# Graph convolution sums moved from fp32 products to split fp32r products, with the division done by logarithm and exponential

## The chip, the cores and the metric

The kernel is one program on one core of a Trainium2 chip. The metric is device time in microseconds (us). The kernel before took 1902.15 us, the median of three runs (1898.41 to 1904.29). All work is written by hand for five engines: TensorE (PE in the profile; its weight loads are PEld), VectorE (DVE), ScalarE (ACT), GpSimd (POOL) and SyncE (SP, which here issues DMAs). They run side by side and wait for one another through semaphores.

## The reference

A graph of 625 nodes with 512 features each and 20000 edges goes through eight layers in a row, each added to the node features x. Only the first, `L0_gnn`, is touched in what it computes. It is three convolutions in a row and a projection of their joined outputs:

```
m     = relu(x[src]) + 1e-7                 # a message per edge and feature
e     = exp(m*t - max over the edges into the same node)
denom = segment_sum(e, dst);  alpha = e / (denom[dst] + 1e-16)
agg   = segment_sum(alpha * m, dst)
h     = relu(layernorm((agg + x) @ w1 + b1)) @ w2 + b2
x1 = conv(x); x2 = x1 + relu(ln(conv(x1))); x3 = x2 + relu(ln(conv(x2)))
out = concat([x1, x2, x3]) @ cw + cb
```

The later layers are a gated mixture of experts, two attention layers on the same graph, another mixture, two relational convolutions, a top-2 mixture, an isomorphism layer (`x + A x`, two products) and a last mixture with low-rank experts.

## The kernel before, in words

A first part, `count_edges`, turns the edge list into a 625 x 625 matrix of edge counts, so that each sum over edges becomes a matrix product. The 625 nodes are five row tiles of 125. The transposed counts lie in SBUF as `CT` (125 x 5 x 626, fp32).

The part `convs` does the three convolutions. One shift for all nodes (the largest message times temperature, found by a small reduce, transpose and broadcast, `shift_vector`) takes the place of the maximum per node. For row tile m of a layer:

- POOL writes the message `M[m]` (`messages_pool`, L819), ACT its exponential into the left half of `EE[m]` (L975), DVE their product into the right half (L902).
- PE adds up `EE[s]` times `CT[s]` over the five source tiles s (`sums`, L1029). The output is transposed, features on partitions: four chunks c of 128 features, two halves h of 313 nodes, and two parts, denominators (part 0) and numerators (part 1). That is 16 PSUM banks' worth for 8 banks, so chunks 0 and 1 are summed first and chunks 2 and 3 follow, each of their four groups as soon as its bank was read.
- For each of the 8 half columns n = 2c + h, ACT copies the numerator out (L982), and DVE clamps the denominator (L910), takes its reciprocal (L913), multiplies (L916) and adds x (L919). The result is `hT`, the h of the reference before w1.
- PE then computes `up(m)` = h w1 (L61, `part_h_columns`). `up(0)` and `up(1)` wait for the first seven half columns, the others for all eight. Normalising, `down(m)` = hidden w2, and `share(m)`, the product with this layer's third of `cw`, follow.

After `share(4)` of one layer the sums of the next begin. Every order is as written in the code; there is no scheduler. A branch (`own_max_*`) that handles a very wide range of messages one node at a time is entered on a flag read from SBUF. With these inputs the three layers' features lie between -5.6 and 7.4 and the temperatures are 1, so the flag stays 0 before and after.

In layer 0, POOL also subtracts out the counts of relation 0 (L887), and SP stores total and relation counts to DRAM and then loads the bias rows into the same buffers (L604, `load_conv_rows`). PE, ACT and DVE wait for those rows with the layer's weights (`L.loaded`) ahead of `up(0)`.

Of the kernel before, what the change touches and what calls it, by code (L numbers as in the profile page):

```python
# [42 lines left out]
BIG = 1e30  # L43

# [47 lines left out]
def count_edges(nc, b, t, load_next):  # L92
# [44 lines left out]
    total = b.total  # L137
    mixed = b.W[1][:, STEPS * D:].rearrange("p (a n) -> p a n", a=STEPS)
# [5 lines left out]
    with nc.Block() as block:  # L144
# [27 lines left out]
        def _(dve):  # L172
# [86 lines left out]
            for c in range(CHUNKS):  # L259
# [29 lines left out]
                if c == 60:  # L289
                    dve.memset(b.ones[:, :], 1.0).then_inc(S["padding"], 1)  # L290
                    dve.memset(b.CT[:, :, NODES:], 0.0).then_inc(S["padding"], 1)
                    dve.memset(b.XT[:, :, NODES:], 0.0).then_inc(S["padding"], 1)
                    dve.memset(total[:, :, NODES:], 0.0).then_inc(S["padding"], 1)
# [28 lines left out]
            dve.tensor_copy(b.CT[:, 0:4, 4 * P:5 * P], PS[0:P, 4, 0:4 * P].rearrange("p (s n) -> p s n", s=4)  # L322
# [3 lines left out]
        def _(act):  # L326
# [31 lines left out]
            def columns_out(d):  # L358

                act.wait_ge(S["turned"], d + 1)  # L360
                act.activation(b.CT[:, 0:4, d * P:(d + 1) * P], PS[0:P, d, 0:4 * P].rearrange("p (s n) -> p s n", s=4),
# [46 lines left out]
            act.activation(b.CT[:, 4, 0:4 * P], PS[0:P, MIX_BANK, 0:4 * P], ACT.Copy).then_inc(S["ct_out"], 1)  # L408
            act.wait_ge(S["turned_low"], TILES)
            act.activation(b.CT[:, 4, 4 * P:5 * P], PS[0:P, COUNT_BANKS - 1, 0:P], ACT.Copy).then_inc(S["ct_out"], 1)  # L410
# [268 lines left out]
def convs(nc, b, t, stages, next_gate=None):  # L679


    LAYERS = len(stages)
    PS = b.psum
    M = b.sb("messages", [P, TILES, D])
    EE128 = b.sb("weights_and_weighted", [128, TILES, D2])
    EE = EE128[0:P, :, :]
    hT = b.sb("h_columns", [128, K, PADDED])
    H2T = b.sb("hidden_columns", [128, 2 * K, NODES])
    den = H2T[:, :, :].rearrange("p k n -> p (k n)")[:, 2 * K * NODES - PADDED:]
    cw = b.sb("cw", [128, K, D])  # L690
    ext = b.sb("extremes", [128, 8])
    corner = b.sb("extremes_on_diagonal", [2, 2])
    wide = b.nc.alloc_sbuf_tensor(f"{b.part}_wide", [P, LAYERS], I32)
    keep = b.sb("keep_shifted", [128, LAYERS])
    H1 = EE

    WIDE_RANGE = 60.0
    mT = hT[:, :, 0:NODES]
    row, no_edge = H2T[:, 0, :], H2T[:, 1, :]
    own_e = H2T[:, 2:2 + K, :]  # L700
    own = [H2T[:, 2 + K, n * K:(n + 1) * K] for n in range(3)]
# [4 lines left out]
        "messages": TILES, "ext": 4, "ext_tile": 3, "ext_turned": 1, "ext_all": 2, "ext_everywhere": 1, "shift": 2,  # L706
        "wide": 2, "weights": TILES, "weighted": TILES, "own_done": 1, "denominators": 2 * K, "numerators": 2 * K,
        "den": 2 * K, "inverse": 2 * K, "num": 2 * K, "agg": 2 * K, "h": 2 * K, "up": TILES, "up_out": TILES,
        "mid_nmr": TILES, "mid_norm": TILES, "mid_turned": TILES, "hidden": 2 * K * TILES, "down": TILES,
        "x_rows": TILES, "x_turned": TILES, "x_columns": TILES, "share": TILES, "share_out": TILES, "cw_in": 16}  # L710
    A = Semaphores(nc, f"{b.part}_all")

    class Layer:

        def __init__(self, layer):
# [12 lines left out]
            self.keep = keep[:, layer:layer + 1]  # L728
# [13 lines left out]
    def half(h):  # L742
        return slice(h * HALF, (h + 1) * HALF)
# [24 lines left out]
    def own_max_vector(dve, L):  # L768
# [5 lines left out]
        with dve.If(flag):  # L774
            if L.before:
                dve.wait_ge(*L.before.at("share", TILES))
            dve.tensor_scalar(mT, b.XT[:, :, 0:NODES], 0.0, 1e-7, ALU.max, ALU.add).then_inc(S["own_messages"], 1)
# [69 lines left out]
    def shift_vector(dve, L):  # L847
# [3 lines left out]
        dve.tensor_scalar(ext[:, 4:5], PS[:, 7, 257:258], -WIDE_RANGE, None, ALU.add).then_inc(A["shift"], 1)  # L851
        dve.wait_ge(*L.at("shift", 2))

# [2006 lines left out]
```

## Time and profile before

| | |
|---|---|
| median of the runs | 1902.15 us |
| the profiled execution: its own time, its span | 1903.63 us, 1901.9 us |
| granted TensorE clock, mean over the span | 0.945 of full speed |
| PE, PEld busy | 1730.4 us (91%), 1188.2 us (62%) |
| DVE, ACT, POOL busy | 910.9 us (48%), 471.9 us (25%), 268.1 us (14%) |
| `convs`, sums of layer 0, 1, 2 begin | 324.52, 473.48, 611.56 us |

A timeline row reads: start, length, engine, line of the code, operation, output<-inputs, shape, count, and in brackets how long the engine had been idle and what released it. Rows that follow each other closely are merged (x160). Each fp32 matmul leaves two records, so 80 matmuls stand as x160; an fp32r matmul leaves one. `art_weights_and_weighted` is `EE`, `part_hidden_columns` in L910 and L913 is the denominator's scratch.

### The profile page before, as it was taken

How to read it: one execution, taken by the hardware profiler on the slowest of the kernel's cores; microseconds unless marked ns; L12 is line 12 of the kernel's file. 1: busy time of each engine (PE TensorE's matmuls, PEld its weight loads, DVE VectorE, ACT ScalarE, POOL GpSimd, SP SyncE). 2: the span in 40 equal slices, each digit the busy share in tenths (PEclk: the TensorE clock that was granted, in tenths of full speed). 3: DMA queues.
4: the chain of work that ended last, by engine and by line, in shares of the span. 5: the costliest groups of instructions: out<-in, count | busy, mean ns of one | idle time of the engine just before them, and what ended most of it. 6: DMA issues, size and time to landing. Idle time of an engine off the chain costs nothing. (4 is left out here: it accounts for less than half of the span.)

```text
span 1901.9 us, 21787 instructions
## 1 busy us (share of the span) xinstructions
PE 1730.4 (91%) x8779; PEld 1188.2 (62%) x8779; DVE 910.9 (48%) x1968; ACT 471.9 (25%) x819; POOL 268.1 (14%) x190
## 2 busy tenths in 40 slices
PE   6999997899999999998889689858999999998897
PEld 4766675544644645786866477647786556645784
DVE  6765477542646645564253425364741112367411
ACT  0221014041041041222264226422211111111320
POOL 0000002101001000232242124311210000212130
PEclk9999998999999999998999799968998989989899
DMA  4577656420301200422000200002204010102100
GB/s 165 217 274 278 254 222 253 151 84 2 137 1 34 78 0 1 159 69 98 8 2 1 89 1 1 1 1 67 94 1 138 0 56 0 51 0 94 54 36 27
DMA packets 43739, 152.21 MB, mean 80 GB/s; under 512 B 5720, under 2 KB 9104, under 8 KB 38530
## 3 DMA queue, kind: packets, MB, share of 16 engines
q1 hardware_dynamic: 42190, 149.22, 21.8%
q10 hardware_dynamic: 1448, 1.59, 0.2%
q8 instruction: 70, 1.15, 0.2%
q14 instruction: 31, 0.25, 0.0%
HBM read 140.30 MB, written 10.50 MB: 79 GB/s over the span
## 5 line engine op out<-in xcount | busy, mean ns | idle before, releaser
L434 PE MATMUL PS<-hot_src,hot_dst 125*125 125x447 bf16 (+4 forms) x1600 | 223.8, 299 | 18.8 <-DVE hot_src L265 18.8
L434 PEld LDWEIGHTS PS<-hot_src,hot_dst 125*125 125x125 bf16 x1600 | 184.2, 137 | 72.9 <-DVE hot_src L265 19.6
L61 PE MATMUL PS<-part_w_high,part_x_high 128*128 128x512 f32 (+1 forms) x392 | 149.3, 381 | 4.3 <-DVE all_X L1227 2.3
L61 PE MATMUL PS<-part_w_low,part_x_high 128*128 128x512 f32 (+1 forms) x392 | 147.6, 376 | 0.0
L61 PE MATMUL PS<-part_w_high,part_x_low 128*128 128x512 f32 (+1 forms) x392 | 146.7, 374 | 0.0
L1308 POOL TENSOR_TENSOR part_w_low<-all_W,part_w_high 128x2048 fp32r<-128x2048 f32 x19 | 89.9, 4732 | 356.6 <-ACT part_w_high L1303 356.6
L1029 PE MATMUL PS<-all_CT,art_weights_and_weighted 125*128 125x313 f32 x480 | 129.6, 432 | 1.1 <-ACT art_weights_and_weighted L975 1.1
L61 PE MATMUL PS<-all_W,part_h_columns 128*125 128x512 f32 x240 | 106.7, 600 | 11.3 <-DMA all_V<-in_L_gnn_cb 8.4
L1029 PEld LDWEIGHTS PS<-all_CT,art_weights_and_weighted 125*128 125x128 f32 x480 | 92.1, 192 | 38.5 <-issue 2.6
L819 POOL TENSOR_SCALAR part_messages<-all_XN 125x512 f32<-125x512 f32 x15 | 28.7, 1919 | 561.0 <-POOLq L2770 319.2
L61 PE MATMUL PS<-all_W,part_hidden_columns 128*125 128x512 f32 x240 | 105.0, 592 | 0.0
L263 DVE TENSOR_SCALAR hot_dst<-iota,ids 125x625 bf16<-125x625 f16 x160 | 61.0, 381 | 67.7 <-PE PS L434 67.6
L61 PEld LDWEIGHTS PS<-part_w_high,part_x_high 128*128 128x128 f32 x392 | 75.0, 191 | 19.4 <-issue 3.2
L61 PEld LDWEIGHTS PS<-all_W,part_h_columns 128*125 128x125 f32 x240 | 44.6, 190 | 65.9 <-issue 57.0
L61 PE MATMUL PS<-relation_counts,part_gated 125*128 125x313 f32 x320 | 84.6, 426 | 0.0
L61 PEld LDWEIGHTS PS<-part_w_high,part_x_low 128*128 128x128 f32 x392 | 75.1, 191 | 14.2
L61 PEld LDWEIGHTS PS<-part_w_low,part_x_high 128*128 128x128 f32 x392 | 75.1, 191 | 13.0
L61 PEld LDWEIGHTS PS<-all_W,part_hidden_columns 128*125 128x125 f32 x240 | 44.1, 188 | 52.2 <-issue 52.2
L61 PEld LDWEIGHTS PS<-relation_counts,part_gated 125*128 125x128 f32 x320 | 60.5, 189 | 24.5 <-issue 1.0
L265 DVE TENSOR_SCALAR hot_src<-iota,ids 125x625 bf16<-125x625 f16 x160 | 70.3, 439 | 0.0
L426 PE MATMUL PS<-all_W,mixer 120*32 120x512 f32 x512 | 62.3, 608 | 8.4 <-DMA all_W<-in_basis 4.3
L2068 PE MATMUL PS<-all_W,part_gathered_columns 128*125 128x512 f32 x160 | 69.3, 592 | 0.0
(386 smaller groups left out, 2883.3 us busy)
## 6 DMA issues: line engine op xcount, KB each, us to landing
all_W<-in_basis SPq DMA_DIRECT2D x32, 2048.0 KB, 8.4
all_W<-in_L_gnn_mw SPq DMA_DIRECT2D x6, 2048.0 KB, 12.2
all_W<-in_L_ffn_W_exp SPq DMA_DIRECT2D x8, 1024.0 KB, 5.4
all_W<-in_L_ffn_experts SPq DMA_DIRECT2D x8, 1024.0 KB, 5.4
all_W<-in_lora_fc SPq DMA_DIRECT2D x8, 1024.0 KB, 10.1
mixed_dram<-all_W SPq DMA_DIRECT2D x2, 2048.0 KB, 15.8
all_W<-mixed_dram SPq DMA_DIRECT2D x2, 2048.0 KB, 9.6
relations_dram<-all_V SPq DMA_DIRECT2D x2, 1691.9 KB
```

The lines of the kernel that those rows point to most:

```text
L61: last = pe.matmul(out, lhsT, rhs, start=(n == 0), stop=(n == len(pairs) - 1))
L263: dve.tensor_scalar(hot_dst[:, slot, :], iota[:, :], ids[:, 1, c:c + 1], None, ALU.is_equal).then_inc(S["hot_ready"], 1)
L265: dve.tensor_scalar(hot_src[:, slot, :], iota[:, :], ids[:, 0, c:c + 1], ids[:, 2, c:c + 1], ALU.is_equal, ALU.mult).then_inc(S["hot_ready ...
L426: last = pe.matmul(PS[32 * c:32 * c + 32, MIX_BANK, :], mixer[:, layer, jj * 32:(jj + 1) * 32], ring[h % 2][0:MIX, (2 * c + j) * D:(2 * c ...
L434: return pe.matmul(PS[0:P, bank, at:at + end - first], hot_dst[:, slot, m * P:(m + 1) * P], hot_src[:, slot, first:end], start=(c == first ...
L819: pool.tensor_scalar(M[:, m, :], b.XN[:, m, :], 0.0, 1e-7, ALU.max, ALU.add).then_inc(A["messages"], 1)
L1029: last = pe.matmul(PS[:, sum_place(c, part, h), 0:HALF], EE[:, s, at:at + 128], b.CT[:, s, half(h)], start=(s == 0), stop=(s == TILES - 1))
L1308: pool.tensor_tensor(self.w[1][:, e % 2, :], W[:, (e % 4) * K * D:(e % 4 + 1) * K * D], self.w[0][:, e % 2, :].bitcast(F32), ALU.subtract) ...
L2068: last = pe.matmul(PS[0:P, m, :], tile_of(yT, a, m), mixed[:, a, :], start=False, stop=(a == STEPS - 1), skip_group_check=True)
```

## The change

In `convs`:

- Counts are kept as fp32r (`edges`), copied once from `CT`. A count is a small whole number and loses nothing. The exponentials e and the products e*m are each split in an fp32r high term and an fp32r remainder, and both are multiplied with the counts: 160 fp32r matmuls a layer instead of 80 in fp32. [...]
- Per row tile, ACT now does the exponential (L1076, in a ring of four buffers), the high term of e (L1081) and that of e*m (L1083); DVE the product (L984) and the low term of e (L986); POOL the low term of e*m (L951).
- The division: ACT takes the logarithm of the denominator (L1096) and the exponential of its negative (L1098), DVE corrects it with one Newton step and multiplies by the numerator, straight from PSUM (two SCALAR_TENSOR_TENSOR), and POOL multiplies the two and adds x (L964, L967).
- The third of `cw` is loaded later, as it shares the buffer `late` with the counts and the ratios. `M` lies in the hidden columns' buffer, so POOL writes it after the last `down` of the layer before.
- In layer 0, DVE writes the first two messages, and finds the largest count (L894 and what follows); a node pair with 4096 edges or more would set the flag of the branch. ACT waits for the store of the counts to DRAM before it writes over them. PE and ACT no longer wait for the bias rows; DVE does.

`CT` is freed after `convs` and loaded from DRAM again in `ffn_top2`, for the isomorphism layer. The stores of counts from 125 partitions are issued in two parts of 112 and 13.

```diff
+LATE = 4 * 314 + K * D
+ROW_PARTS = (slice(0, 112), slice(112, P))
...
-    def messages_pool(pool, L):
-        for m in range(TILES):
-            if L.before:
-                pool.wait_ge(*L.before.at("x_rows", m + 1))
-            pool.tensor_scalar(M[:, m, :], b.XN[:, m, :], 0.0, 1e-7, ALU.max, ALU.add).then_inc(A["messages"], 1)
+    def most_rows_vector(dve):
+        for m in range(TILES):
+            dve.tensor_reduce(most[:, m:m + 1], b.late[0:P, m * PADDED:(m + 1) * PADDED], AX.X, ALU.max).then_inc(A["most"], 1)
...
         @block.sync
...
+                    for rows in ROW_PARTS:
+                        sp.dma_start(b.edges_dram[rows, :], b.late[rows, 0:TILES * PADDED]).then_inc(S["edges_stored"], 16)
                     sp.wait_ge(S["first_counts"], len(PIECES))
...
+                        for rows in ROW_PARTS:
+                            sp.dma_start(b.relations_dram[n, rows], c[rows]).then_inc(b.relations_stored, 16)
+                    sp.wait_ge(b.relations_stored, 64)
...
         @block.gpsimd
...
+                for m in range(TILES):
+                    pool.wait_ge(*L.at("weighted_high", m + 1))
+                    pool.tensor_tensor(low[1][0:P, m, :], M[:, m, :], high[0:P, m, D:].bitcast(F32), ALU.subtract
+                                       ).then_inc(A["weighted_low"], 1)
                 if L.layer == 0:
                     for m, first, end, k, at in PIECES:
                         pool.tensor_tensor(b.first_counts[:, k, at:at + end - first], b.total[:, m, first:end],
...
+                for n in range(2 * K):
+                    c, h = divmod(n, 2)
+                    pool.wait_ge(*L.at("refined", n + 1))
+                    pool.tensor_tensor(hT[:, c, half(h)], hT[:, c, half(h)], ratio[n % 4][:, 0:width(h)], ALU.mult
+                                       ).then_inc(A["agg"], 1)
+                    pool.wait_ge(*L.at("agg", n + 1))
+                    pool.tensor_tensor(hT[:, c, half(h)], hT[:, c, half(h)], b.XT[:, c, half(h)], ALU.add
+                                       ).then_inc(A["h"], 1)
...
         @block.vector
...
-                    dve.tensor_tensor(EE[:, m, D:], EE[:, m, 0:D], M[:, m, :], ALU.mult).then_inc(A["weighted"], 1)
+                    dve.tensor_tensor(M[:, m, :], e_ring[m % E_RING], M[:, m, :], ALU.mult).then_inc(A["weighted"], 1)
+                    dve.wait_ge(*L.at("weights_high", m + 1))
+                    dve.tensor_tensor(low[0][0:P, m, :], e_ring[m % E_RING], high[0:P, m, 0:D].bitcast(F32), ALU.subtract
+                                      ).then_inc(A["weights_low"], 1)
...
-                    dve.reciprocal(den[:, half(h)], den[:, half(h)]).then_inc(A["inverse"], 1)
...
+                    dve.wait_ge(*L.at("ratio", n + 1))
+                    dve.scalar_tensor_tensor(x, PS[:, sum_place(c, 0, h), 0:w], -1.0, ratio[n % 4][:, 0:w], ALU.mult, ALU.mult
+                                             ).then_inc(A["residue"], 1)
+                    dve.wait_ge(*L.at("residue", n + 1))
+                    dve.wait_ge(*L.at("numerators", n + 1))
+                    dve.scalar_tensor_tensor(x, x, 2.0, PS[:, sum_place(c, 1, h), 0:w], ALU.add, ALU.mult
+                                             ).then_inc(A["refined"], 1)
+                if layer == 0:
+                    dve.wait_ge(S["rows_in"], 16 * 3)
...
         @block.scalar
...
-                    act.wait_ge(*L.at("numerators", n + 1))
-                    act.activation(hT[:, c, half(h)], PS[:, sum_place(c, 1, h), 0:HALF], ACT.Copy).then_inc(A["num"], 1)
+                    r = ratio[n % 4][:, 0:width(h)]
+                    act.wait_ge(*L.at("denominators", n + 1))
+                    if n >= 4:
+                        act.wait_ge(*L.at("agg", n - 3))
+                    act.activation(r, PS[:, sum_place(c, 0, h), 0:width(h)], ACT.Ln, bias=tiny[:, :]).then_inc(A["log"], 1)
+                    act.wait_ge(*L.at("log", n + 1))
+                    act.activation(r, r, ACT.Exp, bias=L.keep, scale=-1.0).then_inc(A["ratio"], 1)
...
         @block.tensor
...
                 for c in range(2, K):
                     for h in range(2):
-                        pe.wait_ge(*L.at("den", 2 * (c - 2) + h + 1))
-                        pe.wait_ge(*L.at("num", 2 * (c - 2) + h + 1))
+                        pe.wait_ge(*L.at("refined", 2 * (c - 2) + h + 1))
                         for part in range(2):
                             for s in range(TILES):
-                                sums(c, part, s, h)
+                                for n in range(2):
+                                    sums(c, part, s, h, n)
```

How the built program's instructions stand around three places follows. First ScalarE of the program before, between the sums and the layer normalisation (the copies of the eight numerators, and then the square roots):

```order
L982 ACTIVATE part_h_columns<-PS 128x313 x8
L569 ACT_TABLE_LOAD
L569 ACTIVATE all_root<-all_var 125x1
L995 ACTIVATE part_weights_and_weighted<-part_weights_and_weighted,all_nmr,all_rstd 125x1024
L569 ACTIVATE all_root<-all_var 125x1
```

The same place on ScalarE of the changed program, for the first two of the eight half columns (`late` holds the ratios):

```order
L1096 ACT_TABLE_LOAD
L1096 ACTIVATE late<-PS,part_tiny 128x314
L1098 ACT_TABLE_LOAD
L1098 ACTIVATE late<-late,part_keep_shifted 128x314
L1096 ACT_TABLE_LOAD
L1096 ACTIVATE late<-PS,part_tiny 128x312
L1098 ACT_TABLE_LOAD
L1098 ACTIVATE late<-late,part_keep_shifted 128x312
```

Eight copies have become eight times a logarithm and an exponential, with a table load ahead of each: 16 loads a layer. In the whole program there are 67 table loads where there were 19.

ScalarE of the changed program at the start of layer 1 (`part_h_columns` is the ring of exponentials, `part_hidden_columns` the messages); before, there was one load and one row, the exponential x5:

```order
L1076 ACT_TABLE_LOAD
L1076 ACTIVATE part_h_columns<-part_hidden_columns,part_extremes,all_temperatures 125x512
L1081 ACTIVATE part_terms_high<-part_h_columns 125x512
L1083 ACTIVATE part_terms_high<-part_hidden_columns 125x512
L1076 ACTIVATE part_h_columns<-part_hidden_columns,part_extremes,all_temperatures 125x512
```

Between two exponentials there now stand two copies, of which the second reads what VectorE made of the first exponential.

GpSimd of the program before, from the end of the relation counts of layer 0 on:

```order
L887 TENSOR_TENSOR all_V<-all_W,all_V 125x145
L887 TENSOR_TENSOR all_V<-all_W,all_V 125x330
L887 TENSOR_TENSOR all_V<-all_W,all_V 125x295
L819 TENSOR_SCALAR part_messages<-all_XN 125x512 x10
L857 UNCONDITIONAL_BRANCH
```

The same place on GpSimd of the changed program:

```order
L955 TENSOR_TENSOR all_V<-all_W,all_V 125x330
L955 TENSOR_TENSOR all_V<-all_W,all_V 125x295
L964 TENSOR_TENSOR part_h_columns<-part_h_columns,late 128x314
L967 TENSOR_TENSOR part_h_columns<-part_h_columns,all_XT 128x314
L964 TENSOR_TENSOR part_h_columns<-part_h_columns,late 128x312
L967 TENSOR_TENSOR part_h_columns<-part_h_columns,all_XT 128x312
```

The last two steps of each half column are now behind the ten subtractions of the relation counts.

## Rows read from the trace of the kernel before

**Rows 1.** Timeline, TensorE: sums and start of `up`, layers 0 and 1.

```profile
324.52 44.88 PE L1029 MATMUL PS<-all_CT,art_weights_and_weighted 125*128 125x313 f32 x160 [1.10 <-ACT art_weights_and_weighted L975]
377.76 15.43 PE L61 MATMUL PS<-all_W,part_h_columns 128*125 128x512 f32 x32 [8.36 <-DMA all_V<-in_L_gnn_cb]
...
473.48 42.34 PE L1029 MATMUL PS<-all_CT,art_weights_and_weighted 125*128 125x313 f32 x160
517.32 13.97 PE L61 MATMUL PS<-all_W,part_h_columns 128*125 128x512 f32 x32 [1.50 <-DVE part_h_columns L919]
```

**Rows 2.** Timeline, VectorE: start of layer 1, reciprocal chain, seventh half column in layer 0.

```profile
473.68 0.69 DVE L963 TENSOR_TENSOR all_X<-PS,all_X 125x512 f32<-125x512 f32 x1 [1.91 <-PE PS L61]
491.10 0.48 DVE L910 TENSOR_SCALAR part_hidden_columns<-PS 128x313 f32<-128x313 f32 x1 [13.72 <-PE PS L1029]
494.81 0.48 DVE L910 TENSOR_SCALAR part_hidden_columns<-PS 128x313 f32<-128x313 f32 x1
...
370.20 0.55 DVE L919 SCALAR_TENSOR_TENSOR part_h_columns<-part_h_columns,part_keep_shifted,all_XT 128x313 f32<-128x313 f32 x1
```

**Rows 3.** Chain that ended last: 48 fp32r matmuls 314 wide in a row.

```profile
1836.84 6.93 PE PS L61 x48
```

**Rows 4.** ScalarE by line and shape: busy us, mean ns, idle before.

```profile
L975 ACT ACT_TABLE_LOAD x3 | 3.8, 1283 | 5.5 <-POOL part_messages L819 5.4
L982 ACT ACTIVATE part_h_columns<-PS 128x313 f32<-128x313 f32 x24 | 10.4, 432 | 113.7 <-PE PS L1029 113.7
L1801 ACT ACTIVATE part_q_columns<-PS,part_bq_scaled 128x628 f32<-128x628 f32 x8 | 6.3, 786 | 30.0 <-PE PS L1859 30.0
L1812 ACT ACTIVATE part_scores<-part_scores,part_minus_max 125x626 f32<-125x626 f32 x56 | 45.3, 810 | 72.2 <-DVE part_minus_max L1740 72.2
L1257 ACT ACTIVATE part_w_high<-all_W 128x512 fp32r<-128x512 f32 x12 | 7.4, 617 | 11.0 <-PEq L2770 11.0
L569 ACT ACTIVATE all_root<-all_var 125x1 f32<-125x1 f32 x70 | 14.2, 204 | 209.7 <-DVE all_var L558 209.6
```

**Rows 5.** Timeline, ScalarE: an ACTIVATE and the table load behind it.

```profile
465.51 0.59 ACT L1005 ACTIVATE all_XT<-PS 128x500 f32<-128x500 f32 x1 [6.71 <-PE PS L1094]
466.12 1.28 ACT L975 ACT_TABLE_LOAD   x1
```

**Rows 6.** VectorE and GpSimd by line and shape.

```profile
L902 DVE TENSOR_TENSOR art_weights_and_weighted<-art_weights_and_weighted,part_messages 125x512 f32<-125x512 f32 x15 | 9.6, 685 | 4.0 <-ACT art_weights_and_weighted L975 3.9
L2190 POOL TENSOR_TENSOR all_X<-all_X,part_y 125x512 f32<-125x512 f32 x5 | 6.3, 1269 | 33.9 <-ACT part_y L2322 33.9
L887 POOL TENSOR_TENSOR all_V<-all_W,all_V 125x325 f32<-125x325 f32 x1 | 0.9, 866 | 0.0
```

**Rows 7.** Timeline: VectorE beside a GpSimd TENSOR_TENSOR, two SBUF inputs, then one.

```profile
889.80 2.37 POOL L1690 TENSOR_TENSOR part_w_low<-all_W,part_w_high 128x1024 fp32r<-128x1024 f32 x1 [28.69 <-ACT part_w_high L1791]
890.37 2.46 DVE L1293 TENSOR_TENSOR part_x_low<-all_XT,part_x_high 128x625 fp32r<-128x625 f32 x1 [1.43 <-ACT part_x_high L1285]
...
1738.95 4.96 POOL L1308 TENSOR_TENSOR part_w_low<-all_W,part_w_high 128x2048 fp32r<-128x2048 f32 x1
1739.46 0.80 DVE L2445 TENSOR_TENSOR part_h_columns<-PS,all_XT 128x626 f32<-128x626 f32 x1
```

**Rows 8.** VectorE's read of the flag: min/median/max ns.

```profile
L773 DVEq TENSOR_LOAD <-part_wide x3: 304/317/1506, 330.7 to 612.4; - x3
```

**Rows 9.** Stretches: engines' busy time (count), then clock, DMA share, GB/s.

```profile
515.80:520.00 4.20, 2.70 (x8) 1.26 (x8) 3.92 (x6) 0.43 (x1) 0.00 (x0) 1.00 0.02 4
...
345.00:350.00 5.00, 5.00 (x20) 3.60 (x19) 4.79 (x6) 1.73 (x4) 0.00 (x0) 1.00 0.32 136
375.00:380.00 5.00, 2.23 (x3) 1.16 (x4) 0.00 (x0) 0.00 (x0) 0.00 (x0) 0.50 1.01 324
```

**Rows 10.** SyncE's DMA queue: its waits, us in total, times, longest.

```profile
SPq L604 <- DMA relations_dram<-all_V: 31.6, 1, 31.6
SPq L2159 <- PEq L2159: 82.7, 1, 82.7
```

More of the change, by code:

```diff
@@ L693, in convs @@
     wide = b.nc.alloc_sbuf_tensor(f"{b.part}_wide", [P, LAYERS], I32)
+    gone = b.sb("shifted_gone", [128, LAYERS])
     keep = b.sb("keep_shifted", [128, LAYERS])
-    H1 = EE
-    WIDE_RANGE = 60.0
+    tiny = b.sb("tiny", [128, 1])
+    most = b.sb("most_edges", [P, TILES + 2])
+    big = b.sb("too_many_edges", [128, 1])
+    EXACT = 4096.0
+    WIDE_RANGE = 32.0
+    TINY = 1e-19
+    NOTHING = -1e5
     mT = hT[:, :, 0:NODES]
-    row, no_edge = H2T[:, 0, :], H2T[:, 1, :]
-    own_e = H2T[:, 2:2 + K, :]
-    own = [H2T[:, 2 + K, n * K:(n + 1) * K] for n in range(3)]
+    row, no_edge = (V[:, COUNT_BANKS * WIDE:COUNT_BANKS * WIDE + NODES] for V in b.V)
+    own_e = b.late[:, 0:K * NODES].rearrange("p (k n) -> p k n", k=K)
+    own_steps = b.sb("own_steps", [128, 3 * K])
+    own = [own_steps[:, n * K:(n + 1) * K] for n in range(3)]
     row_counts = b.counts_dram[:, :].rearrange("p (m n) -> m p n", m=TILES)
     PER_LAYER = {
[L706 to L710, printed above, removed]
+        "ext": 4, "ext_tile": 3, "ext_turned": 1, "ext_all": 2, "ext_everywhere": 1, "shift": 2, "wide": 2, "keep": 1,
+        "weights": TILES, "weights_high": TILES, "weights_low": TILES, "weighted": TILES, "weighted_high": TILES,
+        "weighted_low": TILES, "own_done": 1, "denominators": 2 * K, "numerators": 2 * K, "log": 2 * K, "ratio": 2 * K,
+        "residue": 2 * K, "refined": 2 * K, "agg": 2 * K, "h": 2 * K, "up": TILES, "up_out": TILES, "mid_nmr": TILES,
+        "mid_norm": TILES, "mid_turned": TILES, "hidden": 2 * K * TILES, "down": TILES, "x_rows": TILES,
+        "x_turned": TILES, "x_columns": TILES, "share": TILES, "share_out": TILES, "cw_in": 16}
     A = Semaphores(nc, f"{b.part}_all")
@@ L1038, in _ @@
                         pe.wait_ge(*L.before.at("share_out", TILES - 1))
[L1039 to L1042 removed]
+                    if s == 1 and layer == 0:
+                        pe.wait_ge(A["most"], TILES + 2)
+                        pe.transpose(PS[0:2, 7, EDGES_AT:EDGES_AT + P], most[:, TILES:], b.ident[0:P, 0:P]
+                                     ).then_inc(A["most_turned"], 1)
@@ new lines, in _ @@
+                    if s == 3 and layer == 0:
+                        pe.wait_ge(A["most_all"], 2)
+                        pe.matmul(PS[:, 7, EDGES_AT + 126:EDGES_AT + 128], b.ones[0:2, :], corner[:, :], start=True, stop=True
+                                  ).then_inc(A["most_everywhere"], 1)
+                    for n in range(2):
+                        pe.wait_ge(*L.at(TERMS[0][n], s + 1))
+                        for c in range(2):
+                            for h in range(2):
+                                sums(c, 0, s, h, n)
@@ L2772, in run @@
             part(nc, b, t, *args)
-    run(count_edges, lambda sp: load_conv(sp, b, t, 0, loaded[0], 0, with_rows=False))
-    run(convs, [own(n) for n in range(3)], gate_of(3, 9))
+    with nc.sbuf_tensor("late", [128, LATE], F32) as b.late:
+        run(count_edges, lambda sp: load_part(0, sp))
+        run(convs, [own(n) for n in range(3)], gate_of(3, 9))
     with nc.sbuf_tensor("log_counts", [P, TILES, PADDED], F32) as C, nc.sbuf_tensor("edged", [P, TILES], F32) as edged:
```

213 lines of the change are left out of this document (145 added, 68 removed).

## Prediction

> **What bounds the kernel now.** The page says TensorE is busy 91% of the span, so I read the profile for what TensorE does in the three sums and what it waits for behind them. On its timeline [rows 1] the sums of layer 1 start at 473.48, run 42.34 us without a gap, and `up(0)` starts at 517.32, 1.50 us late, released by VectorE's last step of the seventh half column. Layer 2 repeats this within 0.1 us. So in layers 1 and 2 one stretch of 43.8 us from sums to `up` is bound by TensorE, with VectorE just behind: its cycle per half column is 494.81 - 491.10 = 3.71 us [rows 2], most of it the reciprocal. Layer 0 differs: the sums end at 369.4, VectorE's seventh half column is done at 370.20 + 0.55 = 370.75 [rows 2], but `up(0)` starts at 377.76, 8.36 us late, and what released it is a DMA of the bias rows [rows 1]. SyncE had waited 31.6 us for the store of the relation counts ahead of it [rows 10], which ran at 136 GB/s with a third of the DMA engines busy [rows 9].
>
> **The sums themselves.** 80 fp32 products in 42.34 us are 0.529 us each. fp32r products 314 wide follow one another in 6.93/48 = 0.144 us [rows 3], so the 160 new ones need 23.1 us. Taken alone that frees 19 us per layer. The question is who is late instead.
>
> **Feeding the sums, layer 1.** TensorE's 16 products of a row tile take 16 x 0.144 = 2.3 us. The tile's terms come from a ring of three engines. VectorE's last `share_out` ends at 473.68 + 0.69 = 474.37 [rows 2]; only then does it make e*m (0.69 [rows 6], to 475.09). ScalarE rounds it (0.62 [rows 4], to 475.74), and GpSimd subtracts: 512 columns of TENSOR_TENSOR, 1.27 us [rows 6]. The next e*m has two SBUF inputs. Such an operation beside a GpSimd TENSOR_TENSOR [rows 7], started at 890.37, took 2.46 us, to 0.66 us after GpSimd's end at 892.17, where one of the same size with an input in PSUM takes 0.80 in the middle of a GpSimd operation. I take it that it waits: the cycle is 0.62 + 1.27 + 0.69 + three hops of 0.03 = 2.67 us. Without that wait it would be an exponential (0.72 for 512 columns by the row for 626, [rows 4]), e*m and a copy, 2.1, and TensorE's 2.3 would bound. Four cycles: the fifth tile is rounded at 486.4, its low term of e done at 486.5, and the first denominators are complete near 487.0 (0.14 for the hop to TensorE and some 0.3 for the matmul). The read of the flag (0.3 us [rows 8]) is hidden by this.
>
> **The division.** The order on ScalarE has a table load ahead of every logarithm and every exponential, so the cost per half column is two loads of 1.283 [rows 4], a logarithm from PSUM, an exponential from SBUF and four gaps of 0.02. For the logarithm the nearest rows are the plain copy of 313 columns, 0.43, and one with a bias column, 0.786 for 628, which at 0.85 ns a column is 0.52 for 314 [rows 4]; I take 0.52. The exponential with bias is 0.81 for 626, so 0.55. Sum: 2.57 + 0.52 + 0.55 + 0.08 = 3.72 us, bounds 3.55 and 3.90. That is what VectorE's reciprocal cycle cost (3.71): **the table loads take the place of the reciprocal**. They hide behind nothing, since a load sits in ScalarE's own queue. TensorE's 20 products for a half column (2.9 us) and VectorE's two steps are shorter, so ScalarE runs without a pause: seven half columns end at 487.0 + 26.0 = 513.0. Behind the seventh come VectorE's two steps (2 x 0.55, as its L919 [rows 2], and two hops, 1.15), GpSimd's two (0.86 for 325 columns [rows 6], so 2 x 0.84 for 314 and two hops, 1.8; a PSUM input keeps VectorE out of GpSimd's way) and the hop to TensorE: `up(0)` at 516.1, 1.2 us earlier than before.
>
> TensorE will by then have been idle since about 506 (fourth half column refined at 487.0 + 4 x 3.72 + 1.15 = 503.0, then 2.9), where before it waited 1.5 us and kept the full clock [rows 9]. In layer 0 it waited 8.36 us, the granted clock there is 0.50, that is 1.2 GHz, and the first 32 products of `up` took 15.43 instead of 13.97 us [rows 1, 9]. So 1.46 us are to be paid in layers 1 and 2: each ends 0.3 us slower than before.
>
> **Layer 0.** VectorE writes two messages first (2 x 0.55 and a memset, 1.15), so the shift, which one exponential ahead of the first sum at 324.52 [rows 1] was there near 323.6, comes near 324.7; then five reductions over 626 counts (0.80 each by the cost per column of its 0.69 for 512) and two small ones, to 329.3. e*m of tile 0 is there at 330.0, rounded at 330.65, the fifth at 341.4. The first read of a flag took 1.5 us [rows 8], so ScalarE starts dividing near 342.8, when TensorE, cold at first, also has the denominators. Seven half columns: 368.8; `up(0)` at 371.9. GpSimd does the ten relation subtractions (3125 columns at 0.866/325 us [rows 6], 8.3 us) ahead of its first half column, to 351.2, and catches up, as it needs 1.7 of each 3.72 us. `up(0)` no longer waits for the bias rows; VectorE needs them when `up(0)` ends, at 371.9 + 15.43/2 = 379.6. The relation counts leave at 351.3; in parts of 112 rows they should use all DMA engines (324 GB/s where the share is 1.01 [rows 9]), so 3.4 MB take 11 us, and the rows are in by about 372. **Gain 377.76 - 371.9 = 5.9 us**, clock as before.
>
> **The rest.** The store of the counts (1.5 MB from 320 on) has 20 us before ScalarE needs it gone. `cw` is asked for after the division has begun and needed 70 us later. In `ffn_top2` SyncE has 82.7 us in hand [rows 10] against 4 to 11 us for 1.5 MB. I cost these at nothing; without cover the last would be 11 us at most.
>
> **Sum.** -5.9 + 0.3 + 0.3 = -5.3 us. On the profiled execution (1903.63, of which the span is 1901.9) that is 1898.3; on the median of the runs, 1.5 lower, 1896.9. I say 1897.
>
> **Rivals.**
> 1. *VectorE and GpSimd run side by side while splitting* (the wait of [rows 7] not met, as the two instructions rarely overlap). TensorE's 2.3 bounds a tile: 1.4 us less per layer, 1892.7. The chain is tight, so I give it 15%.
> 2. *The loads cost more than their row.* An ACTIVATE of one column takes 0.204 us [rows 4], nearly all pipeline; if each of the 14 loads waited for that to empty, +2.8 us per layer, 1905. Against it [rows 5]: the load starts at 466.12, 0.02 after the ACTIVATE's end. 7%. The Trainium skill, in ScalarE: Activation LUTs, section What ACT_TABLE_LOAD costs, adds a drain of some 1.38 us to each switch; by that figure the estimate would be 19 us more per layer and near 1955. Rows 5 show no such time.
> 3. *One table serves both functions.* Then a half column costs ScalarE 1.1 us, TensorE's 11.6 us for four groups bound, `up(0)` comes at 501 in layer 1 (-16 us) and the sum is about -55: 1847. The same page, section Table sets, says that a set with both exp and ln exists and needs one load; the order of this program has 48 loads more than before, so it is not used. 3%.
> 4. *TensorE falls to 1.2 GHz within the sums*, as it now waits between tiles. A product takes 314/1.2 GHz = 0.262 us, the 65 from the low term of tile 0 (475.8) to the first denominators 17.0, to 492.8 instead of 487.0: 5.8 us later in each of layers 1 and 2, 1908.5, slower than before. It decides from the first gap (1.7 us, waiting for the low term of tile 0); 1.50 us before `up` did not do it [rows 9]. 8%.
> 5. *The bias rows still come late in layer 0.* If the relation store takes its old 31.6 us from 351.3, the rows land near 391 and VectorE stops TensorE for 11 us: 1908. 10%.
>
> The flag's branch opens at a range of 32 instead of 60; the features reach 7.4, so it stays shut (under 1%).
>
> **Numbers.** The forecast itself has 55%: 7 x 3 half columns at +-0.15 us is +-3, the cycle's hops another +-1, so its own range is 1892 to 1901. A difference of 0.3% (5.7 us) is what can be told from none; the bound lies at 1896.4, just under the forecast. Faster by more: 0.25 of the forecast's 0.55, rivals 1 and 3, 0.43. Slower by more (over 1907.9): rival 4, half of 5, the unforeseen, 0.15. Within: 0.42. The range takes in rivals 1, 2 and 5: 1887 to 1909.
>
> **What would show it.** 16 loads of 1.28 us per layer back to back with ACTIVATEs, ScalarE's cycle at 3.7 us; sums of layer 1 over by about 507 and `up(0)` at 516 at a clock of 0.5; VectorE's e*m taking about 1.2 us or starting late from tile 1 on; in layer 0 `up(0)` near 372. Wrong would be: fewer loads, a gap behind each, fp32r products at 0.26 us within the sums, or VectorE waiting for a DMA at `up_out(0)`.

## The result and the profile after

| | median of the runs | range | ratio, 95% interval |
|---|---|---|---|
| before | 1901.8 us (19 runs) | 1897.25 to 1905.87 | |
| changed | 1893.25 us (19 runs) | 1890.03 to 1899.26 | 0.996 (0.9951 to 0.9969) |

The changed kernel is 8.5 us faster; 1897 was forecast. Its profiled execution took 1891.85 us, span 1890.1, granted clock 0.937. PE is busy 1686.7 us, DVE 870.5, ACT 571.0 (471.9 before), POOL 323.6 (268.1).

TensorE in the changed kernel, first layer 1 from its first sums to `up`, then `up(0)` of layers 0 and 2. Columns as in [rows 1]; half columns are now 314 and 312 wide:

```profile
463.64 1.14 PE L1146 MATMUL PS<-part_edges,part_terms_high 125*128 125x314 f32 x4
466.18 0.86 PE L1146 MATMUL PS<-part_edges,part_weights_low 125*128 125x314 f32 x4 [1.41 <-DVE part_weights_low L986]
...
481.82 0.63 PE L1146 MATMUL PS<-part_edges,part_terms_high 125*128 125x314 f32 x1 [2.40 <-DVE part_h_columns L1006]
...
505.90 15.49 PE L63 MATMUL PS<-all_W,part_h_columns 128*125 128x512 f32 x32 [9.83 <-POOL part_h_columns L967]
...
367.10 16.61 PE L63 MATMUL PS<-all_W,part_h_columns 128*125 128x512 f32 x32 [9.81 <-POOL part_h_columns L967]
...
643.54 16.64 PE L63 MATMUL PS<-all_W,part_h_columns 128*125 128x512 f32 x32 [9.82 <-POOL part_h_columns L967]
```

From sums to `up(0)` layer 1 takes 505.90 - 463.64 = 42.26 us, where [rows 1] gave 43.84. The last 9.8 us of it TensorE waits. ScalarE in the same place:

```profile
477.05 1.28 ACT L1096 ACT_TABLE_LOAD   x1 [0.50 <-PE PS L1146]
478.34 0.52 ACT L1096 ACTIVATE late<-PS,part_tiny 128x314 f32<-128x314 f32 x1
478.89 1.28 ACT L1098 ACT_TABLE_LOAD   x1
480.18 0.56 ACT L1098 ACTIVATE late<-late,part_keep_shifted 128x314 f32<-128x314 f32 x1
480.75 1.28 ACT L1096 ACT_TABLE_LOAD   x1
```

The cycle is 480.75 - 477.05 = 3.70 us, of which 2.57 are loads, and the next load follows at once. The granted clock (the column ahead of the last two), in the chunks and before `up(0)`:

```profile
480.00:485.00 5.00, 3.17 (x12) 3.18 (x13) 1.46 (x4) 4.91 (x7) 1.71 (x2) 0.67 0.23 88
485.00:490.00 5.00, 5.00 (x35) 4.81 (x34) 1.43 (x3) 4.92 (x6) 2.46 (x3) 0.99 0.00 0
...
500.00:505.00 5.00, 0.00 (x0) 0.00 (x0) 1.27 (x3) 4.91 (x7) 2.52 (x4) 0.50 0.00 0
```

SyncE's wait for the relation counts in layer 0 fell from the 31.6 us of [rows 10] to:

```profile
SPq L607 <- DMA relations_dram<-all_V: 11.0, 1, 11.0
```

Where the time went, by the starts of GpSimd's first message (320.26 before, 317.72 after), of the sums and of `up(0)`. The last three columns are runs described below:

| stretch, us | before | changed | rows only | split store | neither |
|---|---|---|---|---|---|
| layer 0, first message to `up(0)` | 57.5 | 49.4 | 50.9 | 51.1 | 63.7 |
| `up(0)` to sums of layer 1 | 95.7 | 96.5 | 94.3 | 94.3 | 96.3 |
| sums to `up(0)`, layer 1 | 43.8 | 42.3 | 43.8 | 43.8 | 42.3 |
| `up(0)` to sums of layer 2 | 94.2 | 95.4 | 94.2 | 94.3 | 95.3 |
| sums to `up(0)`, layer 2 | 43.8 | 42.3 | 43.8 | 43.8 | 42.3 |
| first 32 products of `up`, layer 2 | 14.0 | 16.6 | 14.0 | 14.0 | 16.6 |
| sum | 349.1 | 342.5 | 341.0 | 341.3 | 356.5 |

Layers 1 and 2 gain 1.6 us each up to `up(0)` and give it back in `up` and behind. The whole gain stands in layer 0: -8.1 us up to `up(0)`, +0.8 behind it. The two profiled executions differ by 11.8 us, 6.6 of them here. Another 2.5 stand ahead of the first message, in unchanged code: over the 14 profiles of this case that start lies anywhere between 317.72 and 321.60, so it tells nothing. The last 2.6 lie behind the convolutions, where the profiles of before, "rows only" and "split store", the same code there, take 1232.5, 1227.5 and 1231.0 us.

### The profile page after: what moved, and what is told of

The parts are those of the page before. It is cut to its first block and busy times, and to the rows that moved or that the text cites. A ratio compares the mean times of both kernels' runs of the same rounds, so it can differ in the third digit from the quotient of the medians.

```text
span 1890.1 us, 21967 instructions
## 1 busy us (share of the span) xinstructions
PE 1686.7 (89%) x8782; PEld 1174.5 (62%) x8782; DVE 870.5 (46%) x1951; ACT 571.0 (30%) x926; POOL 323.6 (17%) x251
## 3 DMA queue, kind: packets, MB, share of 16 engines
q8 instruction: 70, 1.15, 0.2%
## 5 line engine op out<-in xcount | busy, mean ns | idle before, releaser
L437 PEld LDWEIGHTS PS<-hot_src,hot_dst 125*125 125x125 bf16 x1600 | 184.3, 137 | 71.8 <-DVE hot_src L268 20.5
L63 PE MATMUL PS<-all_W,part_h_columns 128*125 128x512 f32 x240 | 112.0, 624 | 29.5 <-POOL part_h_columns L967 29.5
L848 POOL TENSOR_SCALAR part_hidden_columns<-all_XN 125x512 f32<-125x512 f32 x13 | 25.2, 1965 | 463.2 <-POOLq L2913 316.6
L63 PEld LDWEIGHTS PS<-part_w_high,part_x_low 128*128 128x128 f32 x392 | 75.0, 191 | 14.2
L572 ACT ACTIVATE all_root<-all_var 125x1 f32<-125x1 f32 x70 | 14.3, 204 | 208.4 <-DVE all_var L561 208.4
L1146 PE MATMUL PS<-part_edges,part_terms_high 125*128 125x314 f32 (+1 forms) x240 | 65.4, 334 | 12.6 <-DVE part_h_columns L1006 8.3
```

Of the source, the lines that this page charges most:

```text
L63: last = pe.matmul(out, lhsT, rhs, start=(n == 0), stop=(n == len(pairs) - 1))
L437: return pe.matmul(PS[0:P, bank, at:at + end - first], hot_dst[:, slot, m * P:(m + 1) * P], hot_src[:, slot, first:end], start=(c == first ...
L572: act.activation(b.root[:, m:m + 1], b.var[:, m:m + 1], ACT.Sqrt).then_inc(S[tag + "_root"], 1)
L848: return engine.tensor_scalar(M[:, m, :], b.XN[:, m, :], 0.0, 1e-7, ALU.max, ALU.add)
L1146: last = pe.matmul(PS[:, sum_place(c, part, h), 0:width(h)], terms[:, c * 128:(c + 1) * 128], edges[:, s, half(h)], start=(s == 0 and n == ...
```

## Experiments on layer 0

**Rows only.** The kernel before; the bias rows get their own semaphore, and VectorE alone waits for it:

```diff
-                    load_conv_rows(sp, b, t, L.slot, L.loaded, L.layer)
+                    load_conv_rows(sp, b, t, L.slot, S["rows_in"], L.layer)
...
+                if layer == 0:
+                    dve.wait_ge(S["rows_in"], 16 * 3)
                 dve.wait_ge(L.loaded, L.loads)
```

> The kernel before with one edit: in layer 0 the bias rows have a semaphore of their own, and VectorE alone waits for them, ahead of its first use; TensorE and ScalarE no longer do. Sums and division are as before. My theory, that nearly all the gain of the change came from this wait: VectorE's seventh half column was done at 370.75 and up(0) began at 377.76, so up(0) comes 6.9 us earlier, while the rows land as VectorE first needs them (378): 1902 - 6.9 = 1895, ratio 0.9964. Rival, that the whole change is needed for the gain since VectorE then waits for the same rows in its place: ratio 0.999 to 1.000.

Measured: 1892.6 us, ratio 0.9955 (0.9941 to 0.9968). TensorE's timeline, layer 0:

```profile
371.40 13.97 PE L61 MATMUL PS<-all_W,part_h_columns 128*125 128x512 f32 x32 [1.48 <-DVE part_h_columns L919]
```

`up(0)` comes 6.6 us sooner, and as TensorE waits 1.5 us instead of 8.4 its clock stays up: 13.97 against the 15.43 of [rows 1], which my expectation had left out. One moved wait in the old kernel gives as much as the whole change.

**Wait back.** The changed kernel, with TensorE and ScalarE waiting for the rows again (the same lines the other way).

> The changed kernel with one edit taken back: in layer 0 TensorE and ScalarE wait again for the bias rows with the layer's weights, as before the change. Sums and division are the new ones. My theory, that the gain is the wait's: the rows land near 372 to 373, up(0) starts there instead of at 367.1, which costs 5.5 us and some more of a cold clock: 1893 + 6 = 1899, ratio 0.9985. Rival, that the new division and sums bring a gain of their own in layer 0: 1893, ratio 0.996, since up_out would have waited for the same rows.

Measured: 1895.7 us, ratio 0.9964 (0.9951 to 0.9978). Most of the gain stays; my theory of the wait missed. TensorE's timeline, layer 0:

```profile
371.38 16.22 PE L63 MATMUL PS<-all_W,part_h_columns 128*125 128x512 f32 x32 [10.64 <-DMA all_V<-in_L_gnn_cb]
```

The rows release `up(0)`, but 50.8 us after the first message of that execution (320.59), where ScalarE's chain needs 49.4. They now hold `up(0)` back by 1.4 us, where it was 6.6 in the kernel before (57.5 - 50.9), and that is a second edit's work.

**Split store.** The kernel before, with the store of each relation's counts in two parts:

```diff
-                        sp.dma_start(b.relations_dram[n], c).then_inc(b.relations_stored, 16)
-                    sp.wait_ge(b.relations_stored, 32)
+                        for rows in ROW_PARTS:
+                            sp.dma_start(b.relations_dram[n, rows], c[rows]).then_inc(b.relations_stored, 16)
+                    sp.wait_ge(b.relations_stored, 64)
```

> The kernel before with one edit: the two stores of the relation counts are issued in parts of 112 and 13 partitions, as in the changed kernel. The waits for the bias rows, the sums and the division are as before. My theory after the last runs, that either of two edits is enough for layer 0's gain: the stores take 11 to 12 us instead of 31.6, the rows land near 357 instead of 377.7, up(0) is released by VectorE at 371.4 and at the full clock: 6.4 + 1.5 us less, 1901.8 - 7.9 = 1894, ratio 0.9958. Rival, that the parts are quick only because other transfers are out of their way in the changed kernel: the rows still land after 370 and the ratio is 0.998 or above.

Measured: 1892.9 us, ratio 0.9957 (0.9943 to 0.997). `up(0)` at 371.35, 13.97 long, released by VectorE. SyncE's wait and a stretch during the store (the last three columns are clock, DMA share, GB/s):

```profile
SPq L605 <- DMA relations_dram<-all_V: 9.9, 1, 9.9
```

```profile
340.00:350.00 10.00, 10.00 (x40) 7.18 (x39) 4.67 (x6) 1.73 (x4) 0.00 (x0) 1.00 0.96 309
```

Against 0.32 and 136 GB/s in [rows 9]: 125 partitions in one piece keep a third of the DMA engines busy, 112 and 13 nearly all. (The Trainium skill, DMA: Bandwidth & Descriptors, section Why a DMA increments its semaphore by 16 and not by 1, has the number of engines as the largest divisor of the partition count up to 16. That makes 5 of 16 for 125 and 16 for 112, and both shares agree.) So in the old kernel either edit alone removes layer 0's wait. Both together were not run in it; I expect no more from them, as in each run alone VectorE, and not the rows, already releases `up(0)`.

**Neither.** The changed kernel with both taken back. What is left of the change is its computation.

> The changed kernel with both transport edits of layer 0 taken back: the relation counts are stored in one piece each, and TensorE and ScalarE wait for the bias rows. What is left of the change are the new sums, the new division and the copies of the counts. My theory, that this remainder costs time by itself: GpSimd's counts are done 29.2 us after the layer begins instead of 17.9, the store takes its old 32 and the rows 7, so up(0) starts 68.4 us after the layer begins instead of 57.6 and 1.2 us colder; layers 1 and 2 together lose 0.7. 1901.8 + 12.7 = 1914.5, ratio 1.0067. Rival, that the new sums and division are worth something in layer 0 whatever the rows do: ratio 1.000 or below.

Measured: 1908.35 us, ratio 1.0041 (1.0027 to 1.0055). TensorE's timeline, layer 0:

```profile
385.33 16.43 PE L63 MATMUL PS<-all_W,part_h_columns 128*125 128x512 f32 x32 [23.50 <-DMA all_V<-in_L_gnn_cb]
```

SyncE's wait for the store:

```profile
SPq L607 <- DMA relations_dram<-all_V: 27.3, 1, 27.3
```

GpSimd now finishes the counts later, since it makes the low terms first, and the rows follow: SyncE issues the store 29.2 us after the first message, where it was 17.8 (the store took 27.3 us, not the 32 I had set, so 63.7 instead of 68.4). Without the two transport edits the change makes the kernel slower by 7.7 us; with them it gains 8.5.

That is not what the new sums and division cost by themselves. Of the 7.4 us by which this column of the table is longer, 6.2 are the later rows of layer 0, 0.6 stand behind its `up(0)`, and 0.5 in layers 1 and 2. And where the rows are not late, the rewrite is worth nothing that the times can tell: 1893.25 us with it, 1892.6 and 1892.9 without it ("rows only", "split store"); in the table it is 1.2 to 1.5 us longer.

## Experiments on the division and the terms

**No loads.** `ACT.Ln` in L1096 becomes `ACT.Identity`.

> The changed kernel with the logarithm of each half column replaced by a plain biased copy (Identity), which needs no table of its own, so 48 table loads go and nothing else moves; the layer's quotient is not what the reference asks. My theory, that the loads bound the division: ScalarE's step falls from 3.71 to about 1.13 us, TensorE's 80 products of chunks 2 and 3 (11.5 us) bound instead, and up(0) of layers 1 and 2 starts 27 us after the sums began instead of 42.3. With TensorE kept from a long idle stretch its up shortens by another 1.5 to 2.7 us. In layer 0 the bias rows land near 372 and hold the gain to about 9 us. Sum: 1893 - 2 x 17 - 9 = 1850. Rival, that the chain behind ScalarE (two steps on VectorE, two on GpSimd) is the bound and the loads only fill its waits: up(0) moves by less than 3 us a layer, 1885 or more.

Measured: 1852.45 us, ratio 0.9743 (0.9728 to 0.9758). TensorE's timeline, layer 1:

```profile
484.51 13.97 PE L63 MATMUL PS<-all_W,part_h_columns 128*125 128x512 f32 x32 [0.48 <-POOL part_h_columns L967]
```

27.9 us after its sums began (456.61), where before the change it was 43.8. The table loads are what kept most of TensorE's 19 us a layer from being gained. In layer 0 `up(0)` came only 8.1 us sooner (41.2 after the first message), and not because of the bias rows, as I had expected. GpSimd released it, with its counts ahead of its part of the division; from 340.78 on it works without a pause. GpSimd and TensorE, layer 0:

```profile
340.78 8.01 POOL L955 TENSOR_TENSOR all_V<-all_W,all_V 125x447 f32<-125x447 f32 x10
348.72 0.89 POOL L964 TENSOR_TENSOR part_h_columns<-part_h_columns,late 128x314 f32<-128x314 f32 x1
...
360.79 15.65 PE L63 MATMUL PS<-all_W,part_h_columns 128*125 128x512 f32 x32 [5.78 <-POOL part_h_columns L967]
```

**Batched.** Logarithms and exponentials in groups:

```diff
+    BATCHES = ((0, 1, 2, 3), (4, 5, 6), (7,))
...
+                for batch in BATCHES:
+                    for n in batch:
...                     # ACT.Ln
+                    for n in batch:
...                     # ACT.Exp
```

> The changed kernel with the division in three groups of half columns (0 to 3, 4 to 6, 7): all logarithms of a group, then all exponentials, so 6 table loads a layer instead of 16. Same result. My theory: up(0) comes 13.4 us (first denominators) plus about 20.4 us after the start of the sums instead of 42.3 in layers 1 and 2, TensorE idles 2 instead of 9.8 us, and with the warm clock each of these layers ends 10 us sooner; layer 0 as well, up to the bias rows at 372: 1893 - 31 = 1862. Rival: the first refined half column now comes later (four logarithms ahead of it, 1.6 us) and TensorE starts chunks 2 and 3 later, so that the gain is eaten: 1885 or more.

Measured: 1879.17 us, ratio 0.9877 (0.9862 to 0.9893), half of what I expected. Layer 1, TensorE, ScalarE, GpSimd:

```profile
480.03 0.63 PE L1150 MATMUL PS<-part_edges,part_terms_high 125*128 125x314 f32 x1 [3.63 <-DVE part_h_columns L1007]
...
490.16 0.53 ACT L1097 ACTIVATE late<-PS,part_tiny 128x314 f32<-128x314 f32 x1 [2.36 <-PE PS L1150]
...
493.67 0.86 POOL L965 TENSOR_TENSOR part_h_columns<-part_h_columns,late 128x314 f32<-128x314 f32 x1 [6.71 <-DVE part_h_columns L1007]
...
498.95 15.66 PE L63 MATMUL PS<-all_W,part_h_columns 128*125 128x512 f32 x32 [4.51 <-POOL part_h_columns L968]
```

`up(0)` came 24.9 us after the first denominators (474.02) instead of 20.4. The estimate had left out two things. TensorE had waited 3.63 us and took up chunk 2 at half clock: 21 products stand 0.26 us apart instead of 0.144 (480.45 to 485.93), so the last logarithm of the second group comes 2.4 us later. And it had counted one half column of GpSimd behind the seventh, where three now arrive together: 493.67 to 498.8, 5.1 us.

**Reciprocal.** The new sums, the division on VectorE. ScalarE has no part, and GpSimd only adds x:

```diff
+                    dve.tensor_scalar(r, PS[:, sum_place(c, 0, h), 0:w], 1e-37, None, ALU.max)
+                    dve.reciprocal(r, r)
+                    dve.tensor_tensor(x, r, PS[:, sum_place(c, 1, h), 0:w], ALU.mult)
```

> The changed kernel with the new sums but a division on VectorE: clamp the denominator from PSUM (0.48), reciprocal (2.11), multiply by the numerator straight from PSUM (0.48), and GpSimd only adds x. No logarithm, no Newton step, ScalarE has no part in it. My theory: a cycle of 3.2 us against ScalarE's 3.71, and one GpSimd step less behind the seventh: up(0) 5.5 us earlier in each layer, 1893 - 16.5 = 1877. So the half of the change that moved the division would have cost time. Rival, that it would be the same bound again (as the forecast has it, 3.72 took the place of 3.71): within 3 us of 1893.

Measured: 1880.94 us, ratio 0.988 (0.986 to 0.9899). VectorE's timeline, layer 1:

```profile
472.80 0.48 DVE L1002 TENSOR_SCALAR late<-PS 128x314 f32<-128x314 f32 x1 [0.52 <-PE PS L1133]
473.32 2.12 DVE L1004 RECIPROCAL late<-late 128x314 f32<-128x314 f32 x1
475.47 0.48 DVE L1007 TENSOR_TENSOR part_h_columns<-late,PS 128x314 f32<-128x314 f32 x1
475.87 0.47 DVE L1002 TENSOR_SCALAR late<-PS 128x312 f32<-128x312 f32 x1
```

A cycle of 3.07 us, and from sums to `up(0)` 35.9 us (495.34 - 459.43) instead of 42.3. The logarithm division is dearer than the reciprocal that it replaced, once GpSimd does the reciprocal's addition (0.55 us of VectorE's old cycle): 12 us of the kernel. (This division, and the direct one in the last three runs, leaves out the factor that the branch for wide ranges would need; its flag is 0 here.)

**Warm.** 60 products without use behind chunk 3:

```diff
+                pe.wait_ge(*L.at("refined", 5))
+                for _ in range(60):
+                    pe.matmul(PS[:, 2, 0:EVEN_HALF], high[0:P, 0, 0:128], edges[:, 0, 0:EVEN_HALF], start=True, stop=True)
```

> The changed kernel with 60 products without use (fp32r, 314 wide, into a PSUM bank that is free) on TensorE behind chunk 3, to fill the 9.8 us in which it waits for the seventh half column. Each layer's up then starts at the full clock. My theory: the 32 products of up take 13.97 us in each layer instead of 16.61, 15.49 and 16.64, and up(0) itself starts when it did: 1893 - 6.8 = 1886.5. Rival, with the price of a cold start as the prediction had it (1.46 us for each of layers 1 and 2, none paid back in layer 0): 1890.

Measured: 1886.87 us, ratio 0.9926 (0.9912 to 0.994), 6.4 less than the changed kernel. TensorE's timeline, layer 1:

```profile
495.91 8.94 PE L1203 MATMUL PS<-part_edges,part_terms_high 125*128 125x314 f32 x60 [0.52 <-DVE part_h_columns L1006]
505.18 13.97 PE L63 MATMUL PS<-all_W,part_h_columns 128*125 128x512 f32 x32 [0.34 <-POOL part_h_columns L967]
```

The 32 products took 13.97 us in all three layers, from the same starts in layers 1 and 2 (42.3 after the sums) and from one 0.7 us later in layer 0. The idle stretch's price is the whole excess of 2.64, 1.52 and 2.67 us.

**Low on vector.** `weighted_low` moved from GpSimd (L951) to VectorE, behind L986.

> The changed kernel with the low term of e*m computed by VectorE instead of GpSimd, so that no GpSimd operation with two SBUF inputs runs while the terms are made. My theory, that VectorE's e*m stood behind GpSimd's subtraction (1.02 us in the mean instead of 0.68): the wait goes, a tile costs three VectorE steps of 0.68 and TensorE's 2.3 us bound it, so the division starts about 1.2 us earlier in a layer: 1893 - 3.6 = 1889.5. Rival, that there is no such wait and the two ran at half speed for another reason: e*m keeps its 1.0 us, VectorE becomes the bound with 2.7 us a tile, and the time is 1893 or above.

Measured: 1895.39 us, ratio 0.9968 (0.9955 to 0.9981); no gain. First the changed kernel, layer 1, GpSimd's subtraction and VectorE beside it:

```profile
466.27 1.29 POOL L951 TENSOR_TENSOR part_weighted_low<-part_hidden_columns,part_terms_high 125x512 fp32r<-125x512 f32 x1 [12.28 <-ACT part_terms_high L1083]
466.93 1.18 DVE L984 TENSOR_TENSOR part_hidden_columns<-part_h_columns,part_hidden_columns 125x512 f32<-125x512 f32 x1 [0.80 <-ACT part_h_columns L1076]
468.04 0.68 DVE L986 TENSOR_TENSOR part_weights_low<-part_h_columns,part_terms_high 125x512 fp32r<-125x512 f32 x1
```

And this run, layer 1, then layer 0:

```profile
471.45 0.69 DVE L980 TENSOR_TENSOR part_hidden_columns<-part_h_columns,part_hidden_columns 125x512 f32<-125x512 f32 x1
...
325.14 11.05 POOL L951 TENSOR_TENSOR all_V<-all_W,all_V 125x447 f32<-125x447 f32 x10
330.28 1.64 DVE L980 TENSOR_TENSOR part_hidden_columns<-part_h_columns,part_hidden_columns 125x512 f32<-125x512 f32 x1
```

In layers 1 and 2 the wait is gone, and `up(0)` comes 1.1 us sooner, as expected. In layer 0 GpSimd, with no low terms to make, subtracts the relation counts in the same stretch, and VectorE waits for those: 0.9 to 1.6 us a step in the first two tiles, `up(0)` 3.2 us later (371.75 - 319.20 = 52.6). I had overlooked what moves up into the gap.

**Shared division.** VectorE divides 0, 2, 6, 7 by reciprocal, ScalarE 1, 3 and then 4, 5 by logarithm:

```diff
+    BATCHES = ((1, 3), (4, 5))
+    LOGS = [n for batch in BATCHES for n in batch]
```

> The changed kernel with the division shared out: VectorE divides half columns 0, 2, 6 and 7 by a reciprocal (3.1 us each), ScalarE does 1 and 3, then 4 and 5, with both logarithms and then both exponentials, 4 table loads a layer instead of 16. My theory: TensorE's 11.6 us for chunks 2 and 3 run almost without a gap, the seventh half column is ready about 16 us after the first denominators instead of 28.9, up(0) 12.8 us earlier in layers 1 and 2 and at the full clock (1.5 to 2.7 us more); layer 0 is held back by the bias rows to about 10 us: 1893 - 40 = 1853. Rival, that the two engines get in each other's way (both read PSUM, and GpSimd's steps stand between): half of it, 1873.

Measured: 1858.29 us, ratio 0.9767 (0.9753 to 0.9781). `up(0)` of layer 1 at 486.76, 29.7 us after its sums (42.3), TensorE idle 1.33 us. Layer 0 (40.4 after the first message) is again held up by GpSimd, which gets to its first half column at 349.57, behind the counts.

**Shared division, low on vector.** Both edits together.

> The division shared between VectorE and ScalarE as in the run before it, and in addition the low term of e*m on VectorE instead of GpSimd. If both effects are independent, its time is that of the shared division less what the move of the low term gives by itself (3.6 us by my theory, 0 by the rival): 1849.5 or 1853.

Measured: 1855.59 us, ratio 0.9757 (0.9743 to 0.9772). Its interval overlaps that of the run before it, so the 2.7 us are not told from nothing by the times.

**Counts later.** The same with one wait more:

```diff
                 if L.layer == 0:
+                    pool.wait_ge(*L.at("weighted_low", TILES))
                     for m, first, end, k, at in PIECES:
```

> The version with the shared division and the low term on VectorE, with one wait more: in layer 0 GpSimd starts its ten subtractions of relation counts only when the last low term of e*m is done, so they no longer run beside VectorE's term-making. My theory, that these subtractions (11.05 us) held VectorE's steps at 1.0 to 1.6 us instead of 0.68: every step of layer 0 is back at 0.68, the first denominators come 3 us earlier, and the time is 1855.6 - 3 = 1852.5. Rival, that GpSimd then becomes the bound of layer 0, its 8 us of subtractions standing ahead of its part of the division: within 1 us of 1855.6.

Measured: 1854.09 us, ratio 0.9747 (0.9734 to 0.976). VectorE and GpSimd in layer 0, and what TensorE then waits for:

```profile
330.12 0.69 DVE L985 TENSOR_TENSOR part_hidden_columns<-part_h_columns,part_hidden_columns 125x512 f32<-125x512 f32 x1
...
340.30 7.96 POOL L955 TENSOR_TENSOR all_V<-all_W,all_V 125x447 f32<-125x447 f32 x10 [14.09 <-DVE part_weighted_low L990]
...
359.42 15.66 PE L63 MATMUL PS<-all_W,part_h_columns 128*125 128x512 f32 x32 [2.95 <-POOL part_h_columns L968]
```

The steps are back at 0.69, the first denominators come 2.9 us sooner (21.3 after the first message, 24.1 in the run before it), but `up(0)` only 1.3 (39.2 against 40.5) and colder. Both theories were half right. Without VectorE's term-making beside them, GpSimd's ten subtractions also take 8.0 us instead of 11.1: each engine holds up the other. This is the quickest version, 39 us under the changed kernel, though no more than level with the one before it.

## Why the prediction came out as it did

- *Sums, layers 1 and 2: right.* First denominators 477.05 - 463.64 = 13.4 us after the sums began (forecast 13.5), by a tile cycle of 2.59 (2.67); the sharing rule of [rows 7] held, as "low on vector" showed by removing it. Rival 1 is out.
- *Division: right.* Cycle 3.71 (3.72), sums to `up(0)` 42.3 (42.6); that the loads take the place of the reciprocal is shown by "no loads". No gap around a load, so rival 2 is out. The Trainium skill, ScalarE: Activation LUTs, section What ACT_TABLE_LOAD costs, adds a drain of some 1.38 us to a switch; the rows of ScalarE show 0.01 to 0.03 us between ACTIVATE and load, and the measured time is 62 us below that estimate.
- *Cold clock: mechanism right, price off.* "1.46 us are to be paid in layers 1 and 2" was 1.52 and 2.67, and in layer 0, put at no difference from before, 16.61 against 15.43. The step failed by taking one cold start as the price of all; "warm" gave 6.4 us for the three.
- *Rival 4: half of it happened.* TensorE did fall to 1.2 GHz inside the sums, which the text had named as a sign of being wrong. But it fell behind the first denominators, at the start of chunk 2 after a wait of 2.40 us (0.26 us a product near 482), and not at the first gap, of 1.41 us. It cost nothing, as ScalarE was later still; in "batched" it cost 2.4 us.
- *Layer 0: right in sign, wrong in size, and in what it was put down to.* Forecast -5.9 to `up(0)`, measured -8.1. Start to first division load was 20.5 us, not 22.5: the shift (0.65 later, not 1.15), the reductions with the two small ones 3.9 (4.6), and 0.6 of waiting where 1.4 stood for the flag. From there on it was 28.9 as forecast (29.1). The text counted the earlier `up(0)` as won by the moved wait, with the store's parts as support. In the old kernel each alone suffices ("rows only", "split store"); in the changed one the split store alone keeps most of the gain ("wait back"). The moved wait alone was not run there. By "neither", the rows would land 63.7 us after the first message, and VectorE first uses them at 59.3 (376.98 - 317.72), so my estimate is a wait of some 4 us. The store took 11.0 us as forecast, so rival 5 is out.
- *The sum.* -5.3 forecast, -6.6 in the profiles of the three layers, -8.5 between the medians, whose interval (-5.9 to -9.3) takes in the -6.6. By layer it was -7.3, -0.5 and +1.1 for -5.9, +0.3 and +0.3. That layers 1 and 2 come out together at 0.7, near the 0.6 forecast, is luck: they missed in opposite directions, by the price of the cold clock.

Not tried: the branch of the wide range; one table for both functions (rival 3), which this program never loads; and the reload of `CT` in `ffn_top2` by itself, which the spread behind the convolutions (1227.5 to 1232.5 us in like code) would hide.

## What to carry to other kernels

When a bundle of edits is small in sum, take each transport edit out and put each into the old kernel alone. Here two small edits each gave all of it, and the rewrite that carried them added nothing that could be measured. And when TensorE's work is halved, look first for the engine that sets the next cycle: 3.71 us on VectorE became 3.71 on ScalarE. Of the 19 us a layer that the new products had freed, layer 1 gained 1.6 in the changed kernel, 5.5 with the loads batched, 7.9 with the reciprocal, and 14.2 with the division shared between both engines (4 loads instead of 16).

## What the runs showed that I had not expected

- A small operation waits for GpSimd as well: a 2 x 2 TENSOR_SCALAR on VectorE took 1.24 us beside a GpSimd subtraction, where it takes 0.22 alone:

```profile
332.10 1.30 POOL L951 TENSOR_TENSOR part_weighted_low<-part_hidden_columns,part_terms_high 125x512 fp32r<-125x512 f32 x1 [1.29 <-ACT part_terms_high L1083]
332.19 1.24 DVE L904 TENSOR_SCALAR art_extremes_on_diagonal<-all_ident,part_extremes 2x2 f32<-2x2 f32 x1
```

- The same idle stretch of 9.8 us made the next 32 products 15.49, 16.61 and 16.64 us long, against 13.97 warm, and 15.39 to 16.59 in "neither" and "low on vector". A shorter wait was not cheaper: 7.05 us in "reciprocal" made them 16.09, 16.71 and 17.03.
- A wait of 1.31 us ahead of chunk 2 in layer 0 left the product interval at 0.144 us; one of 2.40 us in layer 1 put it at 0.26.
